# Turning gathered rows by transposing DMAs in a two-layer kernel with routed experts

## The edit

The eight transposes on TensorE, the two PSUM banks they use and the ScalarE copy are left out. SyncE issues one transposing DMA per tile from the gathered rows `xg` to `xgT`, which has three buffers in place of two. A flip waits for the gathered rows, for the product that last read its target buffer, and for the flip before it. The first three flips are issued ahead of the loop over tiles, and the flip of tile n+3 just ahead of the row store of tile n, on the same queue. The gather into a buffer waits for the flip that read it.

```diff
--- before.py
+++ after.py
@@ -247,7 +247,7 @@
     hr = [bv_(142 + 0.5 * i, 256) for i in range(2)]
     hrT = [bv_(143 + 0.5 * i, 256) for i in range(2)]
     rowsb = [bv_(160.5 + 2 * i, C) for i in range(2)]
-    xgT = [bv_(164.5 + 2 * i, C) for i in range(2)]
+    xgT = [bv_(164.5 + 2 * i, C) for i in range(2)] + [bv_(199.5, C)]
     sg = [bv_(168.5 + i, 512) for i in range(2)]
     sgr = [bv_(144, 256), bv_(170.5, 256)]
     wds = [bv_(171 + 2 * k if k < 14 else 144.5 + 2 * (k - 14), C) for k in range(16)]
@@ -311,7 +311,7 @@
 
     rt = sem("route_chain")
     p_ga = sem("p_gate"); p_up = sem("p_up"); a_si = sem("a_silu"); d_h = sem("d_h")
-    p_tx = sem("p_xT"); a_tx = sem("a_xT"); p_gr = sem("p_gu_routed"); a_sr = sem("a_silu_routed"); d_hr = sem("d_h_routed")
+    xt_dn = sem("xT_ld"); p_gr = sem("p_gu_routed"); a_sr = sem("a_silu_routed"); d_hr = sem("d_h_routed")
     p_ht = sem("p_hT"); d_ht = sem("d_hT"); p_dr = sem("p_down_routed"); d_rb = sem("d_rows")
     d_cb = sem("d_combine"); p_y = sem("p_y"); d_y = sem("d_y")
 
@@ -410,7 +410,19 @@
             e.wait_ge(d_ya, 29 + qb)
             for t in range(4 * qb, 4 * qb + 4):
                 e.dma_start(out=yp_r[t], in_=yacc[:, t, :]).then_inc(yp_st[qb], 16)
+        def flip(n):
+            if n >= 3:
+                e.wait_ge(p_gr, n - 2)
+            e.wait_ge(xg_ld[n % NXG], 16 * (n // NXG + 1))
+            if n:
+                e.wait_ge(xt_dn, 16 * n)
+            e.dma_start_transpose(out=xgT[n % 3].rearrange("p (c q) -> p c q", c=8), in_=xg[n % NXG]).then_inc(xt_dn, 16)
+
+        for n in range(3):
+            flip(n)
         for n in range(NTL):
+            if n + 3 < NTL:
+                flip(n + 3)
             if n == NTL - 2:
                 e.wait_ge(p_up, 64)
                 for qb in range(4):
@@ -500,7 +512,7 @@
 
         def xgather(n):
             if n >= NXG:
-                e.wait_ge(p_tx, n - NXG + 1)
+                e.wait_ge(xt_dn, 16 * (n - NXG + 1))
             j = tile_of(n)
             e.indirect_dma_start(out=xg[n % NXG], out_offset=None, in_=xn_d.ap(),
                                  in_offset=bass.IndirectOffsetOnAxis(ap=xidx[:, j:j + 1], axis=0)).then_inc(xg_ld[n % NXG], 16)
@@ -992,21 +1004,13 @@
         ot(31)
 
     def pe_moe(e):
-        def tr(n):
-            e.wait_ge(xg_ld[n % NXG], 16 * (n // NXG + 1))
-            if n >= 2:
-                e.wait_ge(a_tx, n - 1)
-            for ci in range(8):
-                m = e.transpose(bankb(3 + n % 2)[:, ci * 128:(ci + 1) * 128], xg[n % NXG][:, ci * 128:(ci + 1) * 128], ident_bf[:])
-            m.then_inc(p_tx, 1)
-
         def gu(n):
-            e.wait_ge(a_tx, n + 1)
+            e.wait_ge(xt_dn, 16 * (n + 1))
             if n:
                 e.wait_ge(d_hr, n)
             e.wait_ge(gu_ld[n % 3], 16 * (n // 3 + 1))
             for ci in range(8):
-                m = e.matmul(bank(5), xgT[n % 2][:, ci * 128:(ci + 1) * 128], rgu[n % 3][:, ci * 512:(ci + 1) * 512],
+                m = e.matmul(bank(5), xgT[n % 3][:, ci * 128:(ci + 1) * 128], rgu[n % 3][:, ci * 512:(ci + 1) * 512],
                              start=(ci == 0), stop=(ci == 7))
             m.then_inc(p_gr, 1)
 
@@ -1049,12 +1053,9 @@
         e.wait_ge(d_idx, 1)
         for i in range(NS):
             sh(i)
-        tr(0)
         done = NS
         for n in range(NTL):
             gu(n)
-            if n + 1 < NTL:
-                tr(n + 1)
             if n:
                 dn(n - 1)
             while done < shared_due(n):
@@ -1141,12 +1142,6 @@
                 e.wait_ge(d_h, i - 1)
             e.activation(sg[i % 2], bank(0), AF.Silu).then_inc(a_si, 1)
 
-        def tx(n):
-            e.wait_ge(p_tx, n + 1)
-            if n >= 2:
-                e.wait_ge(p_gr, n - 1)
-            e.copy(xgT[n % 2], bankb(3 + n % 2)).then_inc(a_tx, 1)
-
         def silu_r(n):
             e.wait_ge(p_gr, n + 1)
             if n >= 2:
@@ -1156,12 +1151,9 @@
         e.wait_ge(d_ya, 32)
         for i in range(NS):
             silu(i)
-        tx(0)
         done = NS
         for n in range(NTL):
             silu_r(n)
-            if n + 1 < NTL:
-                tx(n + 1)
             while done < shared_due(n):
                 silu(done)
                 done += 1
```

## The program it belongs to

```python
C, H, HS, E, K = 1024, 256, 2048, 16, 4          # per core S = 2048 tokens
sg = xf @ shared_gate_w.T
su = xf @ shared_up_w.T
shared_out = silu(sg) * su @ shared_down_w.T
topk_idx, w, _ = _route(xf, router_w, correction_bias)     # 4 of 16 experts per token
combine = zeros((S, E)).at[arange(S)[:, None], topk_idx].add(w)
g = einsum('sc,ech->esh', xf, gate_w)
u = einsum('sc,ech->esh', xf, up_w)
h = silu(g) * u
routed = einsum('esh,ehc->sc', h * combine.T[:, :, None], down_w)
return shared_out + routed
```

## The kernel as it stood

| what | value |
|---|---|
| measured, median of 3 runs | 1877.43 us (1876.59 to 1906.57) |
| the profiled execution: its own time, and its span | 1868.37 us, 1866.8 us |
| PE, DVE, ACT, POOL busy over the span | 89%, 61%, 47%, 29% |
| 1300 to 1400 us: PE busy, DMA share, GB/s | 98.20 us, 0.64, 170 |
| 1400 to 1500 us: the same | 95.59 us, 0.63, 161 |
| 1500 to 1600 us: the same | 95.04 us, 0.67, 164 |
| 1600 to 1700 us: the same | 96.70 us, 0.47, 127 |
| granted TensorE clock, 1250 to 1700 us | 1.00 |
| routed tiles, first to last gate/up product | about 1231 to 1714 us |

### Its profile

How to read it: one execution, slowest core, us unless ns; L and a number is a source line. 1 busy time by engine, 2 the same in 40 slices (tenths; PEclk the granted TensorE clock), 3 DMA queues, 4 the chain that set the end, 5 groups by cost and what they waited for, 6 DMA issues and landing times.

```text
span 1866.8 us, 31087 instructions; the slowest of 8 cores (1833.2 to 1866.8 us)
## 1 busy us (share of the span) xinstructions
PE 1654.7 (89%) x9536; PEld 733.4 (39%) x9536; DVE 1136.0 (61%) x2044; ACT 869.2 (47%) x1032; POOL 536.5 (29%) x593
## 2 busy tenths in 40 slices
PE   1789967898899999999999798899999999998689
PEld 0344434554543333333333232244444444443234
DVE  3776075666634898888988698623434333343677
ACT  2335523443311888888888688622333232332000
POOL 2210023444310000000000112224555455542652
PEclk9999988999999999999999899999999999999889
DMA  8222612235325755454554304456666667455774
GB/s 213 77 46 40 98 35 80 87 96 120 81 83 148 156 102 79 101 102 68 111 103 68 77 1 91 170 146 192 151 185 140 180 161 188 107 153 147 240 264 154
DMA packets 120124, 225.92 MB, mean 121 GB/s; under 512 B 45536, under 2 KB 62304, under 8 KB 117664
## 3 DMA queue, kind: packets, MB, share of 16 engines
q0 software_dynamic: 86528, 123.83, 33.4%
q1 hardware_dynamic: 33440, 100.11, 15.1%
HBM read 328.56 MB, written 75.90 MB: 217 GB/s over the span
## 4 chain that ended last, share of the span: by engine, by line
PE 60%; DVE 10%; ACT 10%; issue 8%; DMA 7%; POOL 3%; another core or an unknown queue 1%; DVEq 0%; ACTq 0%; SPq 0%; POOLq 0%
PE ps L1042 11%; ACT arena L1259 8%; PE ps L922 8%; PE ps L1009 7%; PE ps L668 5%; PE ps L1075 5%; PE ps L911 4%; PE ps L897 4%; PE ps L1028 3%; PE ps L823 3%; DVE arena L1601 2%; DMA arena<-x 2%; PE ps L1000 2%; PE ps L785 2%; DMA arena<-WvT 2%
## 5 line engine op out<-in xcount | busy, mean ns | idle before, releaser
L1259 ACT ACTIVATE arena<-ps 128x1024 bf16<-128x1024 f32 x512 | 509.5, 1025 | 86.5 <-PE ps L911 56.4
L1647 DVE TENSOR_TENSOR arena<-arena 128x1024 bf16<-128x1024 bf16 x512 | 348.2, 687 | 73.5 <-ACT arena L1259 70.9
L922 PE MATMUL ps<-arena 128*65 128x512 bf16 x1024 | 311.2, 391 | 17.0 <-DVE arena L1601 11.8
L1042 PE MATMUL ps<-arena 128*128 128x512 bf16 x1024 | 232.9, 381 | 6.7 <-DVE arena L1701 5.1
L911 PE MATMUL ps<-arena 64*128 64x512 bf16 x1024 | 200.3, 387 | 12.3 <-DVE arena L1593 9.5
L897 PE MATMUL ps<-arena 128*128 128x512 bf16 x512 | 171.3, 381 | 9.4 <-DMA arena<-Wk 9.4
L1009 PE MATMUL ps<-arena 128*128 128x512 bf16 x648 | 154.4, 381 | 11.4 <-ACT arena L1148 9.1
L1042 PEld LDWEIGHTS ps<-arena 128*128 128x128 bf16 x1024 | 100.0, 98 | 129.5 <-issue 11.0
L1075 PE MATMUL ps<-arena 128*128 128x512 bf16 x512 | 121.0, 395 | 24.0 <-issue 16.3
L1701 DVE TENSOR_TENSOR arena<-arena,ps 128x512 bf16<-128x512 bf16 x64 | 44.0, 688 | 160.0 <-PE ps L1042 99.7
L512 POOL DMA_INDIRECT arena<-wgu_d,arena x81 | 80.5, 993 | 182.4 <-PE ps L1009 151.3
(11 more groups left out here) (197 smaller groups left out, 2289.7 us busy)
## 6 DMA issues: line engine op xcount, KB each, us to landing
rows_d<-arena SPq DMA_DIRECT2D x81, 256.0 KB
arena<-x SPq DMA_DIRECT2D x32, 512.0 KB, 4.2
wgu_d<-wexp POOLq DMA_DIRECT2D x32, 512.0 KB, 5.2
arena<-erel_d SPq DMA_DIRECT2D x16, 992.0 KB, 7.2
x_d<-arena SPq DMA_DIRECT2D x16, 512.0 KB, 3.3
arena<-x_d SPq DMA_DIRECT2D x16, 512.0 KB, 8.4
wdn_d<-wexp POOLq DMA_DIRECT2D x16, 512.0 KB, 5.1
yp_d<-arena SPq DMA_DIRECT2D x16, 512.0 KB, 4.0
```

The costliest lines, as they stand in the source:

```text
L922: k = e.matmul(bank(4 + h2)[0:65], v1[:, kc, hd * VW:hd * VW + 65], attn[s % 4][:, h2 * 512:(h2 + 1) * 512], start=(kc == 0), stop=(kc == 15))
L1042: m = e.matmul(bank(which), w[:, ci, (k % 2) * 128:(k % 2 + 1) * 128], xnT[:, ci, tb * 512:(tb + 1) * 512], start=(ci == 0), stop=(ci == 7))
L1259: e.activation(attn[s % 4], ps[:, (s % 2) * 1024:(s % 2) * 1024 + 1024], AF.Exp).then_inc(a_ex, 1)
L1647: e.tensor_tensor(av_, av_, est[hp % 2][:, :, f0:f0 + 512], ALU.mult).then_inc(d_bm, 1)
```

## Timing with the edit

Change in run time: +1.6%.

The changed kernel takes 1914.04 us (median of 4 runs) against 1877.12 us before; the ratio is 1.0162, with a 95 per cent interval of 1.0124 to 1.0199. Medians here are over all runs of a kernel, while ratios and their intervals leave out the runs in which some cores fell into a slower state, so that a ratio is not the quotient of the medians beside it. Nearly all of the loss lies in the stage of the routed tiles.

| kernel | cores 0 to 7, us | mean |
|---|---|---|
| before | 490.9, 483.0, 485.6, 486.5, 479.7, 474.7, 480.1, 472.8 | 481.7 |
| changed | 505.3, 499.1, 512.9, 515.8, 513.6, 530.5, 513.0, 502.3 | 511.6 |

The account below looks back on a forecast made before the run. The prediction took TensorE to bound the routed stage: 36 us of transposes plus 5 us of waits, about 40 us, gave 1837 us. Charging 5 to 10 us for delays, it forecast 1846 us, range 1830 to 1965 us.

Parts of the forecast that it names:

- forecast gain: Routed stage: 36 + 5, about 40 us, if the flips keep pace, bringing the kernel to 1837 us.
- TensorE bounds the tiles: Routed stage: TensorE is busy 95 to 98 per cent of most of it; 81 gathered tiles pass through in order.
- eight transposes cost it 0.45 us a tile: TensorE, each routed tile: transposes delay the next product by 0.45 us, 36 us over 81 tiles, all on the path.
- 5 us of waits around them: Gate and up products: the 7.7 us wait for ScalarE's copy goes; part of the transposes' 4.7 us for gathered rows stays.
- A flip lands in 4 to 5 us under load: Transposing DMA per tile, 256 KB: 4 to 5 us, started up to three tiles ahead, fits a mean tile near 5.4 us.
- 5 to 10 us for tiles in quick succession: Routed stage: 5 to 10 us charged for successive tiles without a shared block and for delayed gathers and weight loads.
- The rival: Flips take 7 us each, one after another, 567 us against some 480; kernel near 1960 us; slower by over 2 per cent 0.38.

## Review

### Why the prediction was wrong

I forecast 1846 us, some 31 us faster; the kernel took 1914.04 us, 37 us slower (30 us by the ratio). The time lies inside the range of 1830 to 1965 us, but the direction was wrong. In the stage of the routed tiles the sum comes out so, as an estimate from the means of eight cores: 481.7 us before, less the 41 us of forecast gain, plus 10 us of a wait that the transposes had covered, plus 48 us of waits for turned rows, plus 11 us of products at the lower clock (the last from core 3), is 510 us; 511.6 us was measured.

- **TensorE bounds the tiles, and eight transposes cost it 0.45 us a tile, 36 us in all, and 5 us of waits around them go too: half right.** In the changed kernel the down product does follow the gate and up product after 1.73 us. But in the tiles without a shared block the transposes covered the wait for SiLU and VectorE's product. On core 5 TensorE waited 0.5 us in one tile for that before the change, and in 22 tiles after it, 11.4 us together. This is the kernel before and then the changed one (total, times, longest):

```profile
PE ps L1009 <- ACT arena L1148: 8.1, 21, 1.4
...
PE ps L1000 <- DMA arena<-xn_d,arena: 1.9, 2, 1.0
...
PE ps L1018 <- DVE arena L1707: 0.5, 1, 0.5
```

```profile
PE ps L1013 <- DMA arena<-arena: 73.0, 15, 12.1
PE ps L1022 <- DVE arena L1699: 11.4, 22, 0.5
```

  So about 11 of the 36 us were never to be had, and a copy-based kernel without shared-weight loads shows what remains: on cores 4 to 7 its stage is 450.7 us in the mean against 472.6 us for the same kernel with TensorE transposes, 22 us.
- **A flip lands in 4 to 5 us under load: right in the median.** On cores 6 and 7, where the trace times every landing, the median is 4.9 us. What the estimate left out is the spread, 3.0 to 15.6 us, and what a flip takes from the other transfers. It goes in 1,056 packets of mostly 256 B and holds all 16 DMA engines 2.31 us by the whole span's rows (1.9 us on core 5 in the stage), a plain copy of the same 256 KB 0.81 us (0.7 us). In bytes 262,144 B / 2.31 us is 113 GB/s, and at 1.9 us about 135 GB/s, against 324 GB/s for the copy. The Trainium skill, "Advanced Engine Details and Errata", section "X-Bar Transpose (TRN2)", says that "TRN2 transpose DMAs are as fast as regular DMAs" and expects 350 to 400 GB/s per core; here, with a flip of 256 KB between other transfers, the trace does not agree, and the measurement decides.
- **5 to 10 us for tiles in quick succession and for gathers and loads that the extra traffic delays: the step that failed.** It took a flip that fits on the average to fit nearly always. The DMA share of the stage went from 0.61 to 0.63 up to 0.91 to 0.98, the gathers ahead of the flips landed after 6.0 to 7.9 us in the median of a core in place of 4.7 to 5.1 us (cores 4 to 7), and TensorE waited 28 to 73 us on a core for turned rows, 48 us in the mean, in 12 to 15 waits of up to 13.9 us. After such waits it ran products at the lower clock, some 11 us more on core 3. That is about 60 us where 5 to 10 were charged.
- **The rival, 7 us a flip times 81 because the pieces are small, one after the other, 1960 us: the pieces are the cause, the 7 us and the order are not.** The median flip took 4.9 us. The serial order is not what costs: without the wait for the flip before, the kernel took 1919.28 us, ratio 1.0124 with an interval of 1.0003 to 1.0245.

**The main cause of the loss is the small pieces in which the transposing DMA goes, 256 B each.** They hold the DMA engines longer, and the rows of a tile come late more often: TensorE's waits for them from 1250 to 1700 us are 21 us in the mean of cores 4 to 7 with a plain copy, 44 us with pieces of 256 B and 54 us with the flips. With a plain copy of the same 256 KB in its place and nothing else changed the kernel took 1881.13 us, ratio 0.9984 (0.9953 to 1.0014), so the loss of 1.6 per cent was gone. With 1,024 pieces of 256 B, not turned, most of the loss was back: 1907.29 us, ratio 1.0139 (1.0079 to 1.0199). By the mean of all cores the pieces make up about two thirds of what the flips add to the plain copy; whether the turning adds the rest is not shown. The added flips harm even where nobody reads them: put beside TensorE's transposes, they lengthened the tiles' stage from 481.7 to 512.1 us in the mean of the cores, to what it is with the change (511.6 us). There the row stores and the gathers wait for the added flips, so that load and order are not told apart.

**Where the forecast gain went besides** is the second half of the answer, and less firm, since the waits come from single traces. The plain copy's stage is 483.9 us, no shorter than before. Two things took the gain. In front of each tile's product now stand two transfers, the gather and then the copy, and the two long waits of one core (7.85 and 8.40 us) ended about 26 us after the shared expert's weight loads. Without those loads the plain-copy kernel's stage is 24.0 us shorter, the kernel before's only 5.4 us. And on cores 0 to 3 the down product waited 16.6 to 27.2 us for VectorE's copy of the turned hidden rows, even without the loads, against 1.2 to 1.8 us on cores 4 to 7 and 2.0 to 5.5 us on cores 0 to 3 before the change. VectorE there stands behind a ScalarE that waits for an unnamed source (74.6 us, 14 times, on core 3; none on cores 4 to 7). Such waits of ScalarE are on cores 0 to 3 of the kernel before too (11 to 31 us), so the change did not bring them; that the transposes used to cover them is likely and not shown.

Over the runs that the ratios use, the plain-copy kernel without the loads takes 1810 us on cores 4 to 7, against 1839 us for the kernel before without the loads; on cores 0 to 3 it is 1853 against 1863 us. So the forecast gain is there on the cores 4 to 7, and the slowest core, which sets the time, is one of the others: the timed result is 0.9941, level with 0.9929 for the kernel before without the loads. What ScalarE waits for stays open, and so does how far the row stores, queued behind the flips, add to the loss: putting the flips on another queue was not tried.

### What to carry to other kernels

Cost a DMA by its pieces and not by its bytes alone: the same 256 KB held the engines 0.7 us in large pieces and 1.3 us in pieces of 256 B. Look for the packet count and the queue's share, and add (engine time for one) times (how many) to the stage's DMA share. A landing time that is right in the median says little: the flips landed after 4.9 us in the median and TensorE still waited 48 us for them. Taking work off the bounding engine gains only where that work wasn't covering another wait; count the steps in which it did. A path that is moved from an engine to a queue inherits that queue's bursts, so its lead must cover the longest wait, not the mean.

### What the runs showed that I had not expected

- Engines need not be full to lose the time: with 256 B pieces the stage share was 0.79 to 0.83 on cores 2 to 7 and the kernel nearly as slow as with flips at 0.91 to 0.98; with half the flips it was 0.78 to 0.82, and the kernel no faster than before.
- The first flip was issued 27 us ahead of the first tile's product and was on the chain that ended last all the same. It was issued right behind the stores of the row blocks and among the first gathers, and the engines were 0.98 busy from 1205 to 1236 us, until the product started; which of the transfers held it back is not shown. The chain of waits of the changed kernel, core 3 (start, duration):

```profile
1209.39 26.90 DMA arena<-arena
```

- The two groups of four cores reacted differently. Over the runs that the ratios use, the plain-copy kernel took 5 to 14 us less than the kernel before beside it on each of cores 4 to 7, while on cores 1 to 3, the slowest among them, it was level within 2.4 us. The slowest core sets the time, so the kernel showed none of that gain.
